# Three-part rows of the reaction summed out of PSUM by one VectorE reduction for each end of the edges

### Which function is being tuned?

```python
def _L3_gnn_ref(x, edge_src, edge_dst, edge_vals):
    B, K, C, D, E, H = (0.1, 5.0, 1.0, 5.0, 0.9, 0.1)
    n = x.shape[0]
    f = B + x * (1.0 - x / K) * (x / C - 1.0)
    xi = x[edge_src]
    xj = x[edge_dst]
    msg = edge_vals[:, None] * xi * xj / (D + E_ * xi + H * xj)
    f = f + jax.ops.segment_sum(msg, edge_src, num_segments=n)
    return f
...
    h = jnp.maximum(_layernorm(x, axis=-1), 0.0)
    x = x + _L3_gnn_ref(h, src, dst, edge_weight)
```

### What does the change do?

ScalarE's copies of the first part are gone. For each end of the edges VectorE runs one `tensor_reduce` that reads all three parts out of PSUM, with the parts as the innermost dimension (a step of 16 numbers), and writes their sum to `got`. VectorE waits for `gathered` rather than for the copy, and `parts_added` counts one per end rather than two.

```diff
                     pe.wait_ge(S("ohsT_made"), n + 1)
                     if u:
-                        pe.wait_ge(S("parts_added"), 4 * u - 2)
+                        pe.wait_ge(S("parts_added"), 2 * u - 1)
...
                     pe.wait_ge(S("ohdT_made"), u + 1)
                     if u:
-                        pe.wait_ge(S("parts_added"), 4 * u)
+                        pe.wait_ge(S("parts_added"), 2 * u)
...
             for u in range(UNITS):
                 if u >= 2:
                     act.wait_ge(S("rest_made"), 3 * (u - 2) + 1)
-                for k in range(2):
-                    act.wait_ge(S("gathered"), 4 * UNITS + 2 * u + k + 1)
-                    a.copy(got[:, u % 2, k, :, :].rearrange("p (h c) o -> p h c o", h=2), three_parts(k)[:, :, :, 0, :]) \
-                     .then_inc(S("rows3_copied"), 1)
...
                 for k in range(2):
                     rows = got[:, u % 2, k, :, :].rearrange("p (h c) o -> p h c o", h=2)
-                    dve.wait_ge(S("rows3_copied"), 4 * UNITS + 2 * u + k + 1)
-                    for q in range(1, 3):
-                        done(v.tensor_tensor(rows, rows, three_parts(k)[:, :, :, q, :], ALU.add), "parts_added", 4 * u + 2 * k + q)
+                    dve.wait_ge(S("gathered"), 4 * UNITS + 2 * u + k + 1)
+                    done(v.tensor_reduce(rows, three_parts(k).rearrange("p h c q o -> p h c o q"), AX.X, ALU.add),
+                         "parts_added", 2 * u + k + 1)
```

### What did one profiled run look like?

One profiled execution on the slowest core, in us unless ns is written; L12 is line 12 of the kernel. 1 busy time (PEld: TensorE's weight loads), 2 busy tenths in 40 slices (PEclk: granted clock), 3 DMA queues, 4 the chain that ended last, 5 costly groups with the idle time before them and its releaser, 6 DMA issues.

```text
span 6643.0 us, 80210 instructions
## 1 busy us (share of the span) xinstructions
PE 4141.7 (62%) x24589; PEld 2808.9 (42%) x24589; DVE 5348.2 (81%) x7868; ACT 1875.4 (28%) x3874; POOL 2826.2 (43%) x2522
## 2 busy tenths in 40 slices
PE   3522223225776777777777755568888888655554
PEld 1422222223334333333333322257877787544443
DVE  7566666674333999999999989989995999599999
ACT  1166666783111222222222221211111111111111
POOL 3777777600002555555555455546553666000000
PEclk6555555557885877877887766689997999555555
DMA  1111111010000111111111111122221222133332
GB/s 37 39 33 35 35 24 30 20 54 2 1 1 14 44 44 44 41 44 44 41 43 44 42 27 26 28 86 83 84 84 48 84 83 90 64 111 111 112 111 73
DMA packets 192174, 342.46 MB, mean 52 GB/s; under 512 B 71414, under 2 KB 116106, under 8 KB 191267
## 3 DMA queue, kind: packets, MB, share of 16 engines
q1 hardware_dynamic: 130067, 315.83, 14.2%
q0 software_dynamic: 61712, 21.50, 2.6%
HBM read 267.74 MB, written 75.91 MB: 52 GB/s over the span
## 4 chain that ended last, share of the span: by engine, by line
DVE 45%; PE 28%; issue 18%; ACT 4%; POOL 4%; DVEq 1%; DMA 1%; SPq 0%; POOLq 0%; ACTq 0%
PE ps L898 8%; DVE arena L1572 7%; PE ps L838 4%; PE ps L1033 3%; DVE arena L1698 3%; DVE arena L1836 3%; PE ps L985 3%; POOL arena L683 2%; DVE arena L1911 2%; DVE arena L1866 2%; DVE arena L1905 2%; DVE arena L1720 2%; DVE arena L1709 2%; DVE arena L1727 2%; PE ps L772 2%
## 5 line engine op out<-in xcount | busy, mean ns | idle before, releaser
L638 POOL DMA_INDIRECT arena<-h_tab,arena x808 | 886.8, 1097 | 1602.2 <-DMA h_tab<-nodes 805.2
L628 POOL DMA_INDIRECT sorted_d<-arena x808 | 852.1, 1055 | 303.1 <-issue 256.5
L898 PE MATMUL ps<-arena,ident 128*128 128x512 f32 x1616 | 894.4, 704 | 40.8 <-DVE arena L1727 40.8
L1033 PE MATMUL ps<-arena 128*128 128x128 f32 x6000 | 822.2, 297 | 56.1 <-DVE arena L1866 51.1
L1033 PEld LDWEIGHTS ps<-arena 128*128 128x128 f32 x6000 | 765.8, 208 | 71.0 <-issue 65.9
L1006 PE MATMUL ps<-arena 128*128 x6000 | 548.1, 205 | 291.4 <-issue 276.6
L1698 DVE TENSOR_TENSOR arena<-ps,arena 128x1024 f32<-128x1024 f32 (+1 forms) x504 | 577.2, 1187 | 144.6 <-PE ps L879 130.8
L1572 DVE TENSOR_TENSOR arena<-arena,ps 128x128 f32 x1500 | 428.9, 286 | 257.1 <-PE ps L810 102.6
L810 PE MATMUL ps<-arena 128*128 128x128 bf16 x1500 | 226.4, 306 | 648.9 <-DVE arena L1551 568.1
L681 POOL TENSOR_TENSOR arena<-arena 128x160 f32<-128x160 f32 x300 | 380.2, 1267 | 560.6 <-ACT arena L1281 560.6
L1006 PEld LDWEIGHTS ps<-arena 128*128 128x128 bf16 x6000 | 431.9, 105 | 422.8 <-issue 333.2
(11 more groups left out here) (379 smaller groups left out, 7463.0 us busy)
## 6 DMA issues: line engine op xcount, KB each, us to landing
arena<-rows_d SPq DMA_DIRECT2D x300, 640.0 KB, 4.0
comb_d<-arena SPq DMA_DIRECT2D x101, 384.0 KB, 2.8
feat_d<-nodes SPq DMA_DIRECT2D x101, 200.0 KB
arena<-feat_d SPq DMA_DIRECT2D x101, 200.0 KB
arena<-h_tab,arena POOLq DMA_INDIRECT x983, 2.7
sorted_d<-arena POOLq DMA_INDIRECT x808
arena<-fresh_d SPq DMA_DIRECT2D x101, 64.0 KB, 2.8
ef_d<-in_edge_attr_dram SPq DMA_DIRECT2D x1, 6445.0 KB
```

Of the source, the lines that this page charges most:

```text
L628: g.indirect_dma_start(sorted_d, bass.IndirectOffsetOnAxis(idx[:, c:c + 1], axis=0), rec[:, s, t, :], None).then_inc(S(f"scattered{t % 2}" ...
L638: g.indirect_dma_start(hsrc[:, t % 3, s, :], None, h_tab[0], bass.IndirectOffsetOnAxis(from_i[:, c:c + 1], axis=0)).then_inc(S(f"hsrc_in{t ...
L898: mm = pe.matmul(ps[:, 4, :], ident[:, :], terms[:, t % 2, slot, :], start=slot == 0, stop=slot == SLOTS - 1)
L1033: mm = pe.matmul(acc[:, bass.ds(to[c // GRP], P)], ohe[:, (n - 1) % 2, c, :], spread[:, (n - 1) % 2, c, :], start=False, stop=False, skip_ ...
```

### What were the times without the change?

| | |
|---|---|
| time, median of 3 runs | 6641.4 us (6640.76 to 6642.6) |
| the profiled execution's own time | 6644.78 us |
| its span in the profile | 6643.0 us |
| VectorE (DVE) busy over the span | 5348.2 us, 81% |
| TensorE (PE) busy | 4141.7 us, 62% |
| ScalarE (ACT) busy | 1875.4 us, 28% |
| first and last start of the adds of L1905 | 5744.5 and 6623.9 us |
| adds of L1905 | 300, in all 146.5 us |
| copies of L1296 from 6150 to 6600 us | 76, in all 29.5 us |

### What happened to the run time?

About level: a run takes 0.33% more time than it did.

| | before | after |
|---|---|---|
| time, median of 8 runs | 6642.61 us (6640.76 to 6644.78) | 6664.26 us (6663.67 to 6667.41) |
| ratio | | 1.0033, 95% interval 1.0022 to 1.0044 |
| span of the profiled execution | 6643.0 us | 6665.6 us |
| DVE busy from 0 to 5743 us | 4482.18 us | 4480.71 us |
| summing operations, start of first and last | 5744.5, 6623.9 us | 5745.1, 6645.8 us |

The change makes the kernel 21.65 us slower. Next to nothing of that lies ahead of the reaction: VectorE's busy time up to 5743 us is the same within 1.5 us, and the first summing operation starts 0.6 us later. From the starts of the first and the last summing operation one unit of the reaction takes 11.86 us before ((879.4 - 3 x 0.523) / 74) and 12.16 us after ((900.7 - 1.19) / 74); the 0.29 us between them, times 75, is 22 us.

What follows compares the result with a forecast made beforehand. The prediction took VectorE to bound the reaction: two reductions with gaps take 2.39 us against 2.09 us for four adds, a loss of 0.30 us per unit, 22.5 us over 75 units, giving 6664 us (range 6657 to 6671).

Steps and rivals of the forecast that it cites:

- The trade in elements: VectorE's sums: every element is read once, one per step; saved fixed costs don't pay for the third part, 0.30 us per unit.
- freeing ScalarE brings nothing: Reaction: ScalarE's two copies end about 1.9 us before VectorE can use them, so removing them brings nothing.
- One reading beside it: Reaction: the gather was done before ScalarE's copies began, so VectorE's direct wait for it costs nothing.
- The price of one reduction: VectorE's sums: 1.06 ns per element read and 142 ns fixed, so 1.16 us for 960 elements.
- no new wait arises: TensorE gets its banks back some 0.3 us later, but its next gather starts over 3 us after the adds end.
- The route to a faster kernel: VectorE's sums: long reductions stream nearer 0.9 ns per element, two take 2.0 us, about 6635 us; chance of faster 0.03.

### Why was the prediction right?

**The main cause.** The reaction is bound by VectorE (293.19 us busy of 300 in the kernel after), and the change gives VectorE more to do. Two adds of 320 elements with their gaps took 1.05 us for each end of the edges; one reduction of 960 elements takes 1.157 us, 1.19 us with its gap. That is 0.146 us more for each of 150 ends, 21.9 us, against 21.65 us measured (6642.61 to 6664.26 us). With the reduction cut to two of the three parts, and as many outputs as before, it took 824 ns and the kernel 6614.83 us, so the price of a reduction is in the elements it reads: 1.04 ns each, and 0.16 us once for each instruction.

**The trade in elements.** Before, VectorE's two adds stepped through 640 gathered elements for each end (second and third part), taking in the sum so far along with them, and ScalarE brought the first part at no cost to the time. After, VectorE steps through 960. The 320 more take 333 ns; the instruction saved gives back about 0.16 us of fixed cost and 0.035 us of gap. The difference is a loss of some 0.14 us.

**That freeing ScalarE brings nothing.** The prediction said so because the copies ended some 1.9 us before VectorE used them; in the trace it is 2.04 us (6312.50 to 6314.54 us). The sums of that unit in the timeline of the kernel before:

```profile
6314.54 2.06 DVE L1905 TENSOR_TENSOR arena<-arena,ps 128x320 f32<-128x320 f32 x4
```

Right: with the copies gone and VectorE's adds kept, the kernel took 6644.3 us beside 6644.27 us for the kernel before (ratio 0.9990 to 1.0009). One reading beside it was wrong: the prediction had the gather done before the copies began. The gather of both ends ran from 6308.32 to 6312.04 us, so that of the second end finished after the first copy had started at 6311.64. It cost nothing, because VectorE reads the banks only from 6314.54 us on, 2.5 us later. In the changed kernel VectorE's wait for the gather came to 0.9 us, once.

**The price of one reduction.** The prediction drew a line through two short reductions out of PSUM, of 240 and 480 elements, and got 1.16 us for 960. The trace has 1157 ns. The two terms of that line were each a little off, 1.06 ns per element and 142 ns fixed against 1.04 and 158 as the run with 640 elements gives them; at 960 elements the errors nearly cancel, which is luck. So is how closely 6664 us was hit: the forecast added 22.5 us to 6641.4 us, and measured were 21.65 us on top of 6642.61 us. The long reduction of 7500 elements in 7968 ns, taken with the measured fixed part, gives 1.04 ns too. The Trainium skill, page "VectorE: DVE Perf Modes", section "The TRN2 errata — SBUF-src ops pay a fixed extra latency per instruction", gives (N + 151) / 0.96 ns for a float32 `tensor_tensor`. Applied to a reduction with N the elements read, an estimate by that page, it comes to 1157 ns for 960 and 824 ns for 640, and the trace agrees with both; for the two short reductions, of 480 and 240 elements, it gives 657 and 407 ns where the trace has 652 and 397. The section "The perf-mode tier table" of the same page of the Trainium skill lists `tensor_reduce` at 1x, one element per cycle, whatever its type and source; the rate out of PSUM here, 1.04 ns, agrees, if a cycle is taken as 1 / 0.96 ns as in the formula above.

**That no new wait arises.** TensorE's gather starts 3.1 us after the banks are read (6307.21 to 6310.30 us), as forecast. TensorE waits longer ahead of its sums into the nodes, 244.4 us in all against 222.7, but that wait is for VectorE, and the 21.7 us more are the loss seen from the other side.

**The route to a faster kernel that the prediction named**, a long reduction that streams at 0.9 ns per element, doesn't exist here: 1.04 ns with a step of 64 bytes, and the same 1157 ns when three adjacent numbers were added instead. Its 2.0 us for two reductions also left only about 0.10 us for the fixed part of each (1.00 - 0.035 - 0.864), less than the 0.142 us of the prediction's own line; the runs show 0.158 us.

### What carries over to other kernels?

Price an instruction by what it steps through, not by how many instructions it replaces. A float32 reduction here goes by the elements it reads (1157 ns for 960 and 824 ns for 640, with 320 outputs each). An add of two float32 tensors goes by the pairs: 488 ns for 320 pairs, though it takes in 640 numbers, near the 491 ns that 1.04 ns each and 0.158 us once give. Take the price from a row of the same operation, for it doesn't carry over to others. Three operations on 320 elements, whole span of the kernel before:

```profile
L1905 DVE TENSOR_TENSOR arena<-arena,ps 128x320 f32<-128x320 f32 x300 | 146.5, 488 | 11.6 <-ACT arena L1296 1.3
...
L1911 DVE RECIPROCAL arena<-arena 128x320 f32<-128x320 f32 x75 | 160.9, 2146 | 0.0
...
L1907 DVE TENSOR_SCALAR arena<-arena 128x320 f32<-128x320 f32 x75 | 24.6, 327 | 2.6
```

A saved add or reduction was worth about 0.19 us (0.158 us fixed and 0.035 us of gap), or some 185 float32 elements, and folding two adds into a reduction put 320 elements more on the bound engine. Before taking work from an engine, look at who sets the end: ScalarE's copies were free, and they carried a third of the input that VectorE now has to read itself.

The same measurements price a step that wasn't run, as an estimate: with only one add of 320 elements left on VectorE, an end would cost it about 0.52 us. Three parts need two such adds, wherever the parts lie, so another engine would have to add two of them first, and no run shows what that costs. On the way to such forms the Trainium skill, page "PSUM — Partial Sum Buffer", section "Specifications (TRN2)", says that a VectorE instruction may take at most one tensor input from PSUM; no run here shows it.

### What did the runs show that was not expected?

The reduction of 960 elements, its innermost step 64 bytes, took 1157 ns out of PSUM. When ScalarE copied all three parts to SBUF and VectorE reduced them there with the same step, it took 1258 ns (1253 to 1266 over 150 of them), and the kernel 6679.73 us. The same duration had been expected, and only a wait for the copies as a way to a longer time; VectorE didn't wait. Other reductions in SBUF, in the groups view of the kernel before, point to the step:

```profile
L1810 DVE TENSOR_REDUCE nodes<-arena 128x16 f32<-128x256 f32 x25 | 14.5, 579 | 0.9
...
L1629 DVE TENSOR_REDUCE lns<-nodes 128x4 f32<-128x512 f32 x18 | 12.3, 686 | 14.1 <-ACT nodes L1183 14.1
...
L1477 DVE TENSOR_REDUCE stat<-xs 128x25 f32<-128x400 f32 x4 | 2.3, 570 | 0.1
...
L1452 DVE TENSOR_REDUCE arena<-arena 128x12 f32<-128x300 f32 x1 | 0.7, 686 | 0.0
```

Those of 512 and 400 elements add adjacent numbers, and a line of 1.04 ns per element and 0.155 us fits them: it gives 687 and 571 ns. The other two add numbers that lie apart. That of 256 elements, with a step of 64 bytes, would take 421 ns by the same line, and it took 579; that of 300 elements, with a step of 100 bytes, would take 467 ns and took 686, but each execution has only one of it. In PSUM the step made no difference.

The surcharge was 101 ns for 960 elements, 158 ns for 256 and 219 ns for 300, so in these three it doesn't grow with the elements read. They differ in outputs (320, 16, 12), in how many numbers go into one output (3, 16, 25) and in the step as well, so what sets it stays open, and that the step is the cause is not shown: a reduction of adjacent numbers out of the SBUF copy was not tried. The Trainium skill, page "VectorE: DVE Perf Modes", section "The perf-mode tier table", puts `tensor_reduce` at the same rate from SBUF and from PSUM. For adjacent numbers the rows agree with it; where the numbers lie apart, the durations in SBUF are longer than that rate gives, and the measurement decides.
